# Reordering a four-stage token kernel: sums of squares, residual additions and the last pairs of stage one

**Profiler page.** The page is one execution under the profiler, slowest core; times in us unless marked ns, Lnnn a source line. Parts: engine busy times, 40 slices in busy tenths (PEclk is TensorE's granted clock), DMA queues, the critical chain, the costliest instruction groups (busy, mean ns, idle before and its releaser), DMA issues.

```text
span 703.5 us, 20731 instructions
## 1 busy us (share of the span) xinstructions
PE 618.9 (88%) x8004; PEld 554.9 (79%) x8005; DVE 417.4 (59%) x891; ACT 248.4 (35%) x676; POOL 256.7 (36%) x464
## 2 busy tenths in 40 slices
PE   7788999999999999989998876988898729999994
PEld 6677989888898888977667765888888518999994
DVE  4556577867777677766443636866766482342431
ACT  2334444544545445443225203343533301112120
POOL 3113252634616336153231011313231105766662
PEclk9979899999999999999999878988988959999997
DMA  7300101011010010000000342443533101121110
GB/s 258 124 21 20 40 11 40 29 28 38 9 38 28 28 38 9 0 11 11 1 10 12 111 156 62 120 133 110 171 95 106 40 1 47 43 59 58 58 39 10
DMA packets 22218, 39.13 MB, mean 56 GB/s; under 512 B 3632, under 2 KB 16115, under 8 KB 22046
## 3 DMA queue, kind: packets, MB, share of 16 engines
q1 hardware_dynamic: 18574, 29.40, 13.9%
q0 software_dynamic: 3168, 5.48, 2.7%
q10 hardware_dynamic: 432, 3.63, 1.4%
HBM read 27.76 MB, written 11.74 MB: 56 GB/s over the span
## 4 chain that ended last, share of the span: by engine, by line
PE 48%; DVE 19%; issue 12%; POOL 6%; ACT 4%; DVEq 3%; DMA 1%; POOLq 0%; SPq 0%; ACTq 0%
PE ps L496 8%; PE ps L407 7%; PE ps L855 6%; PE ps L480 4%; PE ps L869 4%; PE ps L423 4%; PE ps L448 3%; PE ps L468 3%; DVEq L1373 3%; DVE col L941 3%; DVE sc_a L943 2%; PE ps L432 2%; DVE big L1196 2%; POOL col L1679 2%; PE ps L745 2%
## 5 line engine op out<-in xcount | busy, mean ns | idle before, releaser
L1677 POOL TENSOR_SCALAR col<-col 108x2 f32<-108x2 f32 x44 | 14.8, 337 | 195.2 <-DVE col L914 195.2
L496 PE MATMUL ps<-kblk,qz 64*108 64x144 f32 x792 | 65.6, 327 | 3.1 <-DVE sc_a L1212 1.9
L855 PE MATMUL ps<-kT_all,big 96*128 96x128 f32 (+1 forms) x528 | 63.5, 276 | 1.6 <-DVE big L1356 1.6
L496 PEld LDWEIGHTS ps<-kblk,qz 64*108 64x108 f32 x792 | 60.1, 201 | 5.6 <-DVE sc_a L1212 2.2
L855 PEld LDWEIGHTS ps<-kT_all,big 96*128 96x128 f32 (+1 forms) x528 | 60.7, 190 | 3.9 <-DVE big L1356 3.9
L1658 ACT ACTIVATE big<-ps 128x384 f32<-128x384 f32 x44 | 21.6, 491 | 108.6 <-PE ps L855 108.6
L480 PE MATMUL ps<-wc,xnT_a 96*36 96x96 f32 (+1 forms) x1056 | 52.4, 257 | 0.2 <-DMA xnT_a<-rel_scratch 0.2
L480 PEld LDWEIGHTS ps<-wc,xnT_a 96*36 96x36 f32 (+1 forms) x1056 | 48.6, 118 | 2.0 <-DMA xnT_a<-rel_scratch 0.4
L1429 ACT ACTIVATE pTa<-ps 100x432 f32<-100x432 f32 x66 | 30.7, 530 | 48.5 <-PE ps L506 48.4
L448 PE MATMUL ps<-tokc,xg 128*108 128x192 f32 x264 | 47.0, 328 | 0.5 <-DVE xg L968 0.5
L869 PE MATMUL ps<-big 128*128 x264 | 46.4, 326 | 0.0
(11 more groups left out here) (218 smaller groups left out, 1388.7 us busy)
## 6 DMA issues: line engine op xcount, KB each, us to landing
x_sb<-x_in SPq DMA_DIRECT2D x22, 324.0 KB, 2.8
big<-moe_in SPq DMA_DIRECT2D x8, 672.0 KB, 5.2
wc<-w_in ACTq DMA_DIRECT2D x1, 2834.0 KB, 9.4
rel_scratch<-big SPq DMA_DIRECT2D x6, 445.5 KB
xg<-rel_scratch SPq DMA_DIRECT2D x11, 243.0 KB
rel_scratch<-xnT_c SPq DMA_DIRECT2D x11, 162.0 KB, 2.0
xnT_a<-rel_scratch SPq DMA_DIRECT2D x11, 162.0 KB, 2.2
h_rows<-hres SPq DMA_DIRECT2D x11, 162.0 KB
```

Source lines behind the costliest of these rows:

```text
L496: last = nc.tensor.matmul(dst, q[rows, i0:i0 + TT], k[rows, :, j0:j0 + NTOK], start=(b == 0), stop=(b == GI - 1))
L855: last = nc.tensor.matmul(bank(u, m // 3)[:, m % 3 * TM:(m % 3 + 1) * TM], w1_now[0:HC + c, u, c, m * 128:(m + 1) * 128], mxT[0:HC + c, u, ...
```

**Old kernel.**

| what | value |
|---|---|
| median of 3 runs | 703.07 us (702.53 to 710.51) |
| profiled execution: time, span | 705.43 us, 703.5 us |
| PE busy | 618.9 us (88%) |
| DVE busy | 417.4 us (59%) |
| POOL busy | 256.7 us (36%) |
| ACT busy | 248.4 us (35%) |
| chain that ended last | PE 48%, DVE 19%, issue 12%, POOL 6%, ACT 4% |

**Reference program.**

```python
h = patch_embed(x)                      # RMS norm of pixels, matmul, RMS norm of each image's embedding
h = h + attn0(layernorm(h))             # 12 heads, softmax without the diagonal
h = h + ffn0(layernorm(h))              # three causal attentions, gated: softmax of a 3-way gate, top 2, softmax
h = h + attn1(layernorm(h))             # 12 heads, scores + q.pos_k + pos_q.k, softmax
h = h + moe(layernorm(h))               # 4 experts, one a token: argmax of a gate, gelu MLP
...
def _rmsnorm2d(x, weight):
    ms = jnp.mean(jnp.square(x), axis=(-2, -1), keepdims=True)
    return x * jax.lax.rsqrt(ms + EPS) * weight
```

**Modification.** In a step of stage one, TensorE sums the squares of the new pair between the two value projections of the second block, VectorE adds epsilon between the reciprocal and the product of the softmax, and GpSimd takes the power before the gate's logits, at the end of the same step and not at the start of the next; the weighting of pixels comes after the centring. In the last step and in `finish` the third-from-last pair's norm and projections move behind the last pair's values, the gate's logits of the last pair have a matmul group of their own, its gate runs on GpSimd ahead of the norm of the pair before it, and that pair's projections come later. In the second attention VectorE adds the residual of pair b at the end of a step, not that of c at its start; TensorE's transposes of c do not wait for the copy of b's values; the expert gate has a PSUM bank of its own. Dummy matmuls are added at the start of the second attention and moved at its end. Cut to its core:

```diff
-            def ffn_project(i):
+            def ffn_project(i, logits=None):
                 pe.wait_ge(xnT_s[1], i + 1)
                 project_wide(bk(7)[0:GH, 0:2 * TT], slab("fg1"), 0, GH, xnT_b).then_inc(sem["f_g1_ps"], 1)
                 for n, name in enumerate(("fq", "fk")):
-                    project_halves(bk(3)[:, n * TT:(n + 1) * TT], slab(name), xnT_b)
-                for n, name in enumerate(("fq", "fk")):
-                    last = project_wide(bk(2)[:, 2 * n * TT:2 * (n + 1) * TT], slab(name), 0, 128, xnT_b)
-                last.then_inc(sem["f_qk_ps"], 1)
-
-            def ffn_gate_v(i):
+                    project_halves(bk(2 + n)[:, 2 * TT:3 * TT], slab(name), xnT_b)
+                if logits is not None:
+                    ffn_logits(i, logits)
+                project_wide(bk(2)[:, 0:2 * TT], slab("fq"), 0, 128, xnT_b).then_inc(sem["f_q_ps"], 1)
+                project_wide(bk(3)[:, 0:2 * TT], slab("fk"), 0, 128, xnT_b).then_inc(sem["f_qk_ps"], 1)
+
+            def ffn_gate_v(i, n=None):
                 pe.wait_ge(sem["f_g1_ready"], i + 1)
                 for u in range(2):
                     project_tokens(bk(7)[0:TT, u * C:(u + 1) * C], xnT_b[:, u], slab("fv"))
+                    if u == 0 and n is not None:
+                        embed_square(n)
                 for u in range(2):
                     last = nc.tensor.matmul(bk(7)[0:TT, 2 * C + u * E0:2 * C + (u + 1) * E0], f_g1T[:, u, :],
                                             w("fg2")[0:GH + 1, :], start=True, stop=True)
+                last.then_inc(sem["f_v_ps"], 1)
+
+            def ffn_logits(i, n):
+
+                pe.wait_ge(sem["f_g1_ready"], i + 1)
+                for u in range(2):
+                    last = nc.tensor.matmul(bk(n)[0:TT, 2 * C + u * E0:2 * C + (u + 1) * E0], f_g1T[:, u, :],
+                                            w("fg2")[0:GH + 1, :], start=True, stop=True)
+                last.then_inc(sem["f_l_ps"], 1)
+
+            def ffn_v(i):
+
+                for u in range(2):
+                    last = project_tokens(bk(7)[0:TT, u * C:(u + 1) * C], xnT_b[:, u], slab("fv"))
                 last.then_inc(sem["f_v_ps"], 1)
...
-                if c is not None and n is None:
-                    keep_clock(0, 1)
-                    transpose_norm(2, c)
-                if n is not None:
+                    ffn_gate_v(b, n)
+                if n is not None and b is None:
                     embed_square(n)
-                if c is not None:
+                if c is not None and n is not None:
                     pe.wait_ge(xnT_s[2], c + 1)
                     if a is not None:
                         pe.wait_ge(sem["biased"], a + 1)
                     project_heads("q1", "k1", 4, 5, xnT_c, sem["l1_q_ps"], sem["l1_k_ps"])
-            def finish(b, c):
+            def finish(b, c, d):
                 pe.wait_ge(sem["f_copied"], c + 1)
                 pe.wait_ge(sem["f_v_copied"], c + 1)
+                pe.wait_ge(sem["h2"], d + 1)
                 turn(b, TURN0)
                 ffn_scores(c)
                 pe.wait_ge(sem["vblk_ready"], b + 1)
                 values(b, 3)
-                pe.wait_ge(sem["l1_q_stored"], c)
-                project_out(b, slab("o0"), 4)
-                keep_clock(3, 5)
+                transpose_norm(2, d)
+                project_out(b, slab("o0"), 2)
+                pe.wait_ge(sem["biased"], b + 1)
+                pe.wait_ge(xnT_s[2], d + 1)
+                project_heads("q1", "k1", 4, 5, xnT_c, sem["l1_q_ps"], sem["l1_k_ps"])
+                keep_clock(3, 1)
                 transpose_norm(1, b)
+                keep_clock(3, 1)
+                pe.wait_ge(sem["f_biased"], 2 * c + 1)
+                ffn_project(b, 1)
                 pe.wait_ge(sem["l1_k_stored"], c)
                 ffn_turn(c)
-                ffn_project(b)
+                pe.wait_ge(sem["f_logits"], b + 1)
+                ffn_scores(b)
                 ffn_values(c)
-                ffn_gate_v(b)
+                ffn_v(b)
                 ffn_out(c)
-                pe.wait_ge(sem["f_pn"], c + 1)
-                ffn_scores(b)
-                keep_clock(3, 3)
-                transpose_norm(2, c)
-                keep_clock(3, 1)
-                pe.wait_ge(xnT_s[2], c + 1)
-                project_heads("q1", "k1", 4, 5, xnT_c, sem["l1_q_ps"], sem["l1_k_ps"])
-                pe.wait_ge(sem["f_copied"], b + 1)
                 for n, (name, table) in enumerate((("pk", "relrevT"), ("pq", "relT"))):
                     at = 2 * n * REL
                     project_features(bk(2)[0:128, at:at + REL], slab(name), 0, 128, slab(table))
@@ -697,17 +716,22 @@
                                                 slab(table))
                 last.then_inc(sem["relT_ps"], 1)
                 keep_clock(3, 2)
-                pe.wait_ge(sem["l1_q_stored"], b)
-                pe.wait_ge(sem["l1_k_stored"], b)
-                ffn_turn(b)
+                ffn_turn(b, 0)
                 keep_clock(3, 1)
+                pe.wait_ge(sem["f_v_copied"], b + 1)
+                transpose_norm(2, c, 7)
+                pe.wait_ge(sem["h2"], c + 1)
                 ffn_values(b)
-                keep_clock(3, 1)
+                pe.wait_ge(xnT_s[2], c + 1)
+                project_head("q1", 4, xnT_c, sem["l1_q_ps"])
                 ffn_out(b)
-                keep_clock(3, 5)
+                project_head("k1", 5, xnT_c, sem["l1_k_ps"])
+                keep_clock(3, 2)
                 transpose_norm(2, b)
                 keep_clock(3, 1)
                 pe.wait_ge(xnT_s[2], b + 1)
+                pe.wait_ge(sem["l1_q_stored"], b)
+                pe.wait_ge(sem["l1_k_stored"], b)
                 project_heads("k1", "q1", 5, 4, xnT_c, sem["l1_k_ps"], sem["l1_q_ps"])
             pe.wait_ge(sem["fills_ready"], 1)
...
-            def step1(a, b, c):
+            def step1(a, b, c, idle=0):
                 if a is not None:
                     if b is not None:
                         pe.wait_ge(sem["biased2"], a)
                     scores(NP + a)
+                    keep_clock(1, idle)
                 if b is not None:
                     if c is not None:
                         pe.wait_ge(xnT_s[4], c)
+                        pe.wait_ge(sem["choice_step"], c)
                     pe.wait_ge(sem["vblk_ready"], NP + b + 1)
                     turn(NP + b, TURN1)
                 if a is not None:
@@ -797,27 +823,31 @@
                 if b is not None:
                     pe.wait_ge(sem["pT_ready"], 3 * (NP + b) + 3)
                     values(NP + b, 0)
-                if c is not None:
-                    if b is not None:
-                        pe.wait_ge(sem["oT_ready"], NP + b + 1)
+                if c is not None and a is not None:
                     transpose_norm(4, c)
+                if c is not None:
                     pe.wait_ge(sem["h3"], c + 1)
                     pe.wait_ge(sem["choice_step"], c)
                 if b is not None:
                     project_out(NP + b, slab("o1"), 7)
                 if c is not None:
+                    if a is None:
+                        keep_clock(0, 1 if b is not None else 3)
+                        transpose_norm(4, c)
+                        keep_clock(0, 1)
                     pe.wait_ge(xnT_s[4], c + 1)
                     for u in range(2):
-                        last = project_tokens(bk(7)[0:TT, 2 * C + u * NE:2 * C + (u + 1) * NE], xnT_b[:, u], slab("gate"))
+                        last = project_tokens(bk(1)[0:TT, u * NE:(u + 1) * NE], xnT_b[:, u], slab("gate"))
                     last.then_inc(sem["gate_ps"], 1)
+            keep_clock(1, 2)
             step1(0, None, None)
-            step1(1, 0, None)
+            keep_clock(1, 3)
+            step1(1, 0, None, 5)
             step1(2, 1, 0)
             with pe.Fori(1, NP - 2) as i:
                 step1(i + 2, i + 1, i)
...
+                if n is not None:
+                    embed_norm(n)
                 dve.wait_ge(sem["row_sum"], 2 * at + 2)
                 V.tensor_tensor(pp[:].rearrange("p (g x) -> p g x", x=64)[:, :, 0:NTOK], p3,
                                 row_sum.unsqueeze(2).broadcast_to([TT, 2 * H, NTOK]), ALU.mult)\
...
                 if c is not None:
                     ffn_centre(c)
+                    if n is not None:
+                        weigh_pixels(n, 0)
...
+                if n is None:
+                    ffn_gate_hidden(b)
+                    residual(c, sem["f_y_ps"], c, 6, sem["h2"])
+                    probabilities(a)
+                    dve.wait_ge(sem["h2"], c + 1)
+                    norm_stats(2, c)
+                    ffn_convolve(b)
+                    dve.wait_ge(xnT_ps[1], b + 1)
+                    norm_apply(2, c)
+                    return
...
-            def finish(b, c):
+            def finish(b, c, d):
                 ffn_centre(c)
```

(115 more changed lines are left out.)

31 lines of the change are left out of this document (14 added, 17 removed).

**Predicted.** TensorE was taken to bound stage one's steps, a chain of dependences its end. Gains of 11 + 9 + 5 + 4 + 4 = 33 us, less 3 for new waits, gave 673 us; 8 in 10 between 663 and 688 us.

**After the run.** Run time went down by 4.7%.

The changed kernel takes 673.04 us (median of 10 runs, 669.52 to 682.23); the kernel before, run beside it, takes 706.85 us (702.53 to 713.27). The ratio is 0.9527, 95% interval 0.9491 to 0.9564. The profiled execution took 676.88 us, its span is 675.0 us. Medians here are of all executions, and ratios leave out those in the chip's slower state (682.23 us here, and 695.94 us with the second attention's old order).

What follows compares the result with a forecast made beforehand.

Steps and rivals of the forecast that it cites:

- the end of stage one: End of stage one: moving the third-from-last pair's projections gives about 4 us, early logits and gate first some 5; together 9 us.
- the second attention with its last steps: Second attention: transposes before the copy 5 us, fewer score slowdowns 4, start dummies and earlier end residuals about 4.
- stage one's steps: Stage one's steps: TensorE's whole 1.19 us wait for the first norm goes in 9 steps, 11 us.
- new waits: Whole kernel: 3 us taken off the summed gain of 33 us for new waits, leaving 30.
- part of these falls to go, 4 us in all: Second attention's scores, 2.46 us one step and 4.66 the next at the lower clock: shorter waits save 4 us.
- 5 us for the transposes: Second attention: transposes put before the copy of the values fill that wait, 0.6 us a step in 9 steps.
- just in time: Stage one's steps: the gate's chain on GpSimd must end before the norm's power, but only just; whole wait counted away.
- the third pair's projections: End of stage one: third-from-last pair's projections, moved behind the last pair's work with transposes and a dummy, give about 4 us.
- the earlier gate: End of stage one: early logits and the last gate ahead of the other pair's power on GpSimd give some 5 us.
- a common term of 4 us of gain with the dummies: Second attention: dummy matmuls at its start and earlier residuals at its end give about 4 us more.
- The way to no gain: Second attention: tighter VectorE order lengthens TensorE's waits, clock falls every step, 20 us lost, time near 693 us.

**Why the prediction was right.**

The forecast was 673 us, and the kernel takes 673.04 us against 706.85 before. The ways in which time was to be won are the right ones, but the exact hit is luck, twice over. The forecast took 30 us off a first median of 703.07 us, while 33.8 us were won from 706.85. And of its terms only that for the end of stage one is near what was measured. Kernels that differ in one part each show it:

| part | forecast, us | measured, us | the two kernels |
|---|---|---|---|
| the second attention with its last steps | 5 + 4 + 4, with dummies | 19.4, without | before 707.12; this part changed alone 687.72 |
| the end of stage one | 9 | 8.8, with dummies | 687.72; the end changed too 678.94 |
| stage one's steps | 11 | 5.9 | 678.94; the changed kernel 673.04 |
| new waits | -3 | not measured apart | |

**The main cause: the second attention keeps TensorE's upper clock.** From the first to the last bias of the scores it takes 97.7 us, 116.7 before. The new order of that stage, made alone on the kernel before, took 687.7 us against 707.1. In the old order every second step held one unbroken gap before the transposes, of 1.60 us once and then of 1.76 us, and behind it the granted clock fell to its lower level (1.2 GHz of 2.4) for 6.8 us: the 36 products of the scores took 4.66 us and not 2.46, and steps of about 10.4 and 14.0 us alternated. In the new order a step takes 9.77 us with the clock at 1.00. That saves 0.6 us on a fast step and 4.2 us on a slow one.

**Two orders make the gap, and taking away either is enough.** With the residual at the start of a step, the norm's power goes ahead of GpSimd's two products, and the second of these runs beside VectorE's subtraction, which then takes 2.2 us. ScalarE's exponential waits for the subtraction, and the copy of the values stands behind the exponential, so that the copy is ready only 1.76 us after TensorE has ended the values. If the transposes of the norm wait for that copy too, all of this is one gap. Put back into the changed kernel (the nine steps are those from the second to the last bias of the scores):

| put back | kernel, us | step, us | clock in nine steps |
|---|---|---|---|
| nothing | 673.0 | 9.77 | 1.00 |
| the transposes' wait for the copy | 679.6 | 10.10 | 1.00 |
| the residual at the start of a step | 677.6 | 10.71 | 1.00 |
| both | 695.8 | 10.1 and 14.3 | 0.86 |

In the nine steps the two alone cost 2.3 and 5.4 us (93.36 and 96.41 against 91.04); together they cost 20.6 us (111.66). The rest, 12.9 us, is the lower clock: TensorE's busy time for the same products is 13.2 us longer (101.06 against 87.84). The medians move with several us of scatter from stage one, and so the steps are the better measure. Why the gaps came in every second step only can be read from the rows, though no run tried it: while the scores run at the lower clock, GpSimd takes the power before they end, its products start sooner against the subtraction, this takes 1.26 us again, and the gap is 0.7 to 0.9 us.

The term that was mis-sized is that of the clock. The forecast expected "part of these falls to go, 4 us in all", beside 5 us for the transposes. All falls went: in the same nine steps TensorE's busy time fell by 10.8 us (98.67 to 87.84), although ten more matmuls, of dummies, ran in them, and its idle time by 7.7 us (10.87 to 3.20). The Trainium skill, "TensorE: Matmul & The Clock Gate", section "A second HAM failure mode: psum-queue depth-cycling", tells of a kernel whose clock swings between its two levels because TensorE idles briefly and often between groups of matmuls. This trace agrees in so far as gaps under 2 us went ahead of the falls; gaps of 0.31 to 1.00 us in every step left the clock up.

**GpSimd's product beside VectorE's subtraction** is part of why a residual of 0.56 us costs 0.94 us a step. With the norm's power ahead of the spreading of the keys, the second product (0.91 us) falls on the subtraction, which takes 2.21 us and not 1.26. With GpSimd's order turned round and the residual left at the start, the subtraction took 1.26 us and the step 10.30 us: 0.41 of the 0.94 us went, and 0.53 stayed, now with a late norm. The Trainium skill, "GPSIMD Engine Reference", section "1. Specifications", states that GpSimd shares its SBUF interfaces with VectorE and contends with VectorE's instructions that have two SBUF inputs; the subtraction is one, and the trace agrees.

**Stage one's steps gave far less than forecast.** The forecast counted the whole wait of 1.19 us away in nine steps, 11 us. The wait did fall to 0.28 us, and a new one of 0.55 us appeared, for the probabilities weighted by the gate. A step went from 29.00 to 28.78 us, 1.6 us in seven. The step that failed is the reading that the gate's chain on GpSimd only had to end "just in time" for the norm; it was also the next limit behind the norm. Measured from the transposes of the probabilities at the step's start, the gate's weights are ready 8.9 us later, 9.1 us before. One pair of comparisons in that chain takes 1.9 to 2.0 us, while VectorE subtracts and weighs pixels. With stage one's steps put back it takes 1.14 us, and so it does in the changed kernel's last step, which has no pixels to weigh; with neither beside it, 0.6 us. With the old order of stage one put back the kernel took 678.9 us, 5.9 us more; of that the steps account for 1.6 us, and the rest stays open.

**The end of stage one came out as forecast.** 9 us were forecast, 4 from the third pair's projections and 5 from the earlier gate. Two kernels that differ in this end, and in the dummies of the next stage, took 687.7 and 678.9 us. From the mask of the last scores to the arrival of the gate's weights it is 9.4 us less, to the first product of the relative terms 8.7 us less (45.94 for 54.68 us). To the first bias of the second attention it is 11.6 us less; the kernel with only the second attention changed needed 105.2 us there, like the 104.8 us before, while this kernel and the seven that share its end needed 92.1 to 94.2 us. How it divides between the projections and the gate was not tried.

**The last steps gave time back.** They were booked in a common term of 4 us of gain with the dummies and cost 4.8 us. TensorE's transposes of the last probabilities now wait for a semaphore of the expert gate behind VectorE's residual. Timeline of the changed kernel:

```profile
511.78 0.55 DVE L958 TENSOR_TENSOR hres<-ps,hres 108x384 f32 x1
...
513.36 0.17 DVE L1267 TENSOR_TENSOR sc<-ps,wc 108x8 f32 x1
...
513.62 1.56 PE L511 MATMUL ps<-tokc,pp 108*100 108x108 f32 x12 [1.41 <-issue]
...
518.19 2.87 PE L407 MATMUL ps<-wc,oT 96*108 96x192 f32 x8 [0.73 <-ACT oT L1482]
```

The same two groups of TensorE before:

```profile
547.11 1.29 PE L506 MATMUL ps<-tokc,pp 108*100 108x108 f32 x12
...
551.75 1.47 PE L407 MATMUL ps<-wc,oT 96*108 96x192 f32 x8
```

The output projection takes 2.87 us at the lower clock, 1.47 before, and four of the dummies in that part run at half speed too. With VectorE's residuals alone put back, the same transposes waited 0.48 us, the clock stayed up there, and the part from the last bias to the experts' products took 23.1 us, not 26.8. With TensorE's changed last steps it is 23.1 to 27.0 us over all traces, 22.0 and 21.8 us in the two with the old ones. The dummy matmuls at the start of the second attention show no gain in the steps: without them the kernel took 675.3 us, 2.3 us more, while its nine steps were 1.8 us shorter.

**The way to no gain did not come.** It needed VectorE's tighter order in the second attention to make TensorE wait longer, so that the clock fell in every step; TensorE waits 0.31 us before the output projection, where one wait was 0.71 to 0.91 or 1.60 to 1.76 us before.

**What to carry to other kernels.**

A short wait of a nearly full TensorE is priced by its place: look whether it joins another into one gap, and whether the matmuls behind it take twice their time, before counting only its own length. Two waits that meet cannot be valued by removing one after the other; take both away, and each alone. And where a wait is removed, look up which chain on the other engines ends next, since the step gives only the distance to that. Where the start of a kernel scatters by several us from run to run, the spacing of its steady steps shows a small change and the median does not.

**What the runs showed of the hardware.**

- The granted clock fell behind unbroken gaps of 1.58 to 1.76 us in every second step of the second attention, for 6.8 us as a rule; behind one other gap of 1.58 us it stayed up. It held at 1.00 through nine steps with a gap of 0.81 us, with gaps of 0.88 and 0.31 us parted by 0.57 us of transposes, and with one of 1.00 us. Those steps have no unbroken gap between 1.02 and 1.58 us, so whether the longest gap counts or the sum of a step's gaps is open.
- VectorE's subtraction of 108 x 864 values took 1.06 us undisturbed, 1.26 us where a GpSimd product over two SBUF operands of 0.91 us ran beside it for 0.35 us, and 2.2 us where that product fell wholly on it and the one before it on its first 0.4 us.
- GpSimd's pair of comparisons of 108 x 3 values took 0.6 us alone, 1.14 us beside that kind of subtraction (108 x 648), and 1.9 to 2.0 us beside the subtraction and the weighting of pixels behind it.
